# Two layers of routed experts around a state-space scan: layer 0 in two groups, and packed B and C rows

### Which function is being tuned?

```python
# layer 0, experts (tokens: 8 x 512, width 128, hidden width 512)
scores, idx = jax.lax.top_k(sigmoid(normed @ router_w.T), 2)
w = scores / (scores.sum(-1) + 1e-6)
g = shared(normed) + sum_over_the_two(w * expert(normed))
...
# layer 1, scan: B_x and C_x are 16 numbers per head and token, d is 8 wide
A_bar = jnp.exp(dt_t[..., None] * A[None, :, None, :])
h = A_bar * h + (dt_t * x_t)[..., None] * B_t[:, :, None, :]
y_t = jnp.einsum('bhdn,bhn->bhd', h, C_t)
...
# layer 1, experts
h = gelu(x @ w1[e] + b1[e]);  out = h @ w2[e] + b2[e]
```

### What was edited?

Layer 0 gets two groups of two pairs, each with its own table, and 23 + 23 blocks in place of 39. The eight later pieces of the shared expert move behind the second group. The plan before the first scan now holds 38 units in place of 53, and the states are interleaved with 1.25 halves each for 76 states and 1.5 from there, in place of mostly one. B and C rows: a compaction now makes rows for four states per feature slot, high and low part are laid into the two halves of the partitions by four transfers (`pack`), and a spread is one matmul over both. The scan's input is written to the tile `hb`, and the scan runs in place there, so B needs one PSUM bank; the bank set free becomes a second one for C. The B spread of the next state is issued ahead of the expert halves of a state.

```diff
-PAIRS = [[0, 1, 2, 3], [], [0, 1], [2, 3]]
+PAIRS = [[0, 1], [2, 3], [0, 1], [2, 3]]
...
 AT = {
-    "gather0": [22, 28, 34, 40],
-    "chain": [2, 5, 28, 34, 40, 46],
-    "route1": [4, 9, 40, 52],
-    "dt": [11, 24, 40, 56, 72, 88, 104],
-    "gather1": [76, 80, 86, 92, 113, 117, 121, 126],
-    "chain2": [82, 86, 92, 98, 117, 122, 126, 130],
+    "gap": 8,
+    "scatter": [2, 2, 1, 2],
+    "gather0": [38, 41, 46, 51],
+    "chain": [2, 6, 40, 44, 50, 56],
+    "route1": [6, 12, 50, 60],
+    "dt": [9, 22, 40, 56, 72, 88, 104],
+    "gather1": [84, 88, 92, 96, 116, 119, 122, 125],
+    "chain2": [88, 92, 96, 100, 120, 123, 126, 129],
     "single": 4,
 }
-PACE = "1" * 8 + "0" * 14 + "1" * 48 + "1211" * 9 + "1" * 40
+PACE = "1211" * 19 + "1212" * 20
...
     begin(0)
...
-    upto(2 * ENDS[0])
-    halves(2)
-    take(ENDS[0])
-
+    begin(1)
+    upto(2 * ENDS[0] + 2)
     go(*gathers(0, 0), *gathers(0, 1), ("x_load", 0), ("x_load", 1))
-    halves(6)
+    halves(AT["gap"])
...
         go(("scan", t))
         if t > 0:
             go(("m", t - 1), ("sum", t - 1))
+        if t + 1 < B * NS:
+            go(("spread_b", t + 1))
         halves(int(PACE[t]))
         if at[0] == 2 * limit[0]:
             half()
         go(("spread_c", t))
-        if t + 2 < B * NS:
-            go(("spread_b", t + 2))
         if t + 1 < B * NS:
             go(("bx", t + 1))
...
-    PB, PC = [psum(f"PB{i}") for i in range(2)], psum("PC")
+    PB, PC = psum("PB"), [psum(f"PC{i}") for i in range(2)]
...
+        def pack(b, s):
+            sp.wait_ge(gm_taken, GM_USE["set", b, s] + 1)
+            if b >= 1:
+                sp.wait_ge(c_done if s >= 2 else b_done, (b - 1) * NS + HALF * (s % 2 + 1))
+            for h in range(2):
+                for k in range(2):
+                    sp.dma_start(bc[k * P // 2:(k + 1) * P // 2, 2 * s + h, :].bitcast(F32),
+                                 hl[h * P // 2:(h + 1) * P // 2, k, :].bitcast(F32)).then_inc(packed[s], 16)
...
         def spread(n, s, bank, done):
-            pe.matmul(bank[:, :], pick[:, n % HALF, :], bch[:, s, :], start=True, stop=False)
-            pe.matmul(bank[:, :], pick[:, n % HALF, :], bcl[:, s, :], start=False, stop=True).then_inc(done, 1)
+            pe.matmul(bank[:, :], pick[:, n % SET, :], bc[:, s, :], start=True, stop=True).then_inc(done, 1)
 
         def spread_b(t):
             b, n = divmod(t, NS)
             if n % HALF == 0:
-                pe.wait_ge(gm_taken, GM_USE["set", b, n // HALF] + 1)
-            if t >= 2:
-                pe.wait_ge(scan_made, t - 1)
-            spread(n, n // HALF, PB[t % 2], b_done)
+                pe.wait_ge(packed[n // HALF], 64 * (b + 1))
+            if t >= 1:
+                pe.wait_ge(bx_made, t)
+            spread(n, n // SET, PB, b_done)
 
         def spread_c(t):
             b, n = divmod(t, NS)
             if n % HALF == 0:
-                pe.wait_ge(gm_taken, GM_USE["set", b, 2 + n // HALF] + 1)
-            if t >= 1:
-                pe.wait_ge(m_made, t)
-            spread(n, 2 + n // HALF, PC, c_done)
+                pe.wait_ge(packed[2 + n // HALF], 64 * (b + 1))
+            if t >= 2:
+                pe.wait_ge(m_made, t - 1)
+            spread(n, (NS + n) // SET, PC[t % 2], c_done)
...
         def set_high(b, s):
             act.wait_ge(gm_done, GM_USE["set", b, s] + 1)
-            if b >= 1:
-                done = c_done if s >= 2 else b_done
-                act.wait_ge(done, (b - 1) * NS + HALF * (s % 2 + 1))
-            act.activation(bch[:, s, :], GM[:, :], ACT.Identity).then_inc(set_hi, 1)
+            if GM_SETS[b, s]:
+                before = next(k for k in GM_SETS if GM_SETS[k] == GM_SETS[b, s] - 1)
+                act.wait_ge(packed[before[1]], 64 * (before[0] + 1))
+            act.activation(hl[:, 0, :], GM[:, :], ACT.Identity).then_inc(set_hi, 1)
...
         def state_in(t):
             b = t // NS
             dve.wait_ge(b_done, t + 1)
             dve.wait_ge(u_made, b + 1)
-            dve.tensor_tensor(PB[t % 2][:, :], u[b % 2][:, :], PB[t % 2][:, :], ALU.mult).then_inc(bx_made, 1)
+            if t > HST:
+                dve.wait_ge(y_sum, sums_to(t - HST))
+            dve.tensor_tensor(hb[t % HST][:, :], u[b % 2][:, :], PB[:, :], ALU.mult).then_inc(bx_made, 1)
 
         def state_scan(t):
             dve.wait_ge(bx_made, t + 1)
             dve.wait_ge(abar_made, t + 1)
-            if t > HST:
-                dve.wait_ge(y_sum, sums_to(t - HST))
-            dve.tensor_tensor_scan(hb[t % HST][:, :], abar[:, t % AST, :], PB[t % 2][:, :], 0.0,
+            dve.tensor_tensor_scan(hb[t % HST][:, :], abar[:, t % AST, :], hb[t % HST][:, :], 0.0,
                                    ALU.mult, ALU.add).then_inc(scan_made, 1)
```

More of the change, by code:

```diff
@@ L14 @@
 WROW = 2 * C * P + C + P
-NS, HALF = 16, 8
+NS, HALF, SET = 16, 8, 4
 LN_EPS, RMS_EPS, SUM_EPS, TEMP = 1e-5, 1e-8, 1e-6, 0.9
@@ L22, in units @@
     for o in range(4):
-        if o < 2:
-            out += [("shared", *divmod(i, 2)) for i in (range(LEAD) if o == 0 else range(LEAD, 2 * B))]
+        shared = {0: range(LEAD), 2: range(LEAD, 2 * B)}.get(o, ())
+        out += [("shared", *divmod(i, 2)) for i in shared]
         out += [("block", o, k) for k in range(BLOCKS[o])]
@@ L44 @@
 ORD = {m: i for i, m in enumerate(m for m, u in enumerate(UNITS) if u[0] == "block")}
-ENDS = [LEAD + BLOCKS[0], 16 + sum(BLOCKS[0:2]), 16 + sum(BLOCKS[0:3]), 16 + sum(BLOCKS)]
+ENDS = [LEAD + BLOCKS[0]] + [2 * B + sum(BLOCKS[:o + 1]) for o in (1, 2, 3)]
 def plan():
@@ L101, in begin @@
     def begin(o):
-        limit[0] = ENDS[o] + (2 * B - LEAD if o == 0 else 0)
+        limit[0] = ENDS[o]
         ahead(at[0] // 2)
@@ L116, in plan @@
     halves(2)
-    go(("rank", 0, 0), ("place", 0, 0), *scatters(0, 0)[0:3], ("logits", 1), ("xT", 0), ("stats", 2), ("power", 2),
-       *scatters(0, 0)[3:], ("xT", 1), ("route", 1), ("rank", 0, 1), ("place", 0, 1), ("norm", 1), ("load", 3))
+    go(("rank", 0, 0), ("place", 0, 0), *scatters(0, 0)[0:3], ("logits", 1), *scatters(0, 0)[3:], ("route", 1))
     halves(1)
+    go(("rank", 0, 1), ("place", 0, 1), *scatters(0, 1), ("open", 0, 0), ("xT", 0), ("stats", 2), ("power", 2), ("xT", 1), ("norm", 1), ("load", 3))
     for stages in (
[L121 to L124, removed]
+            [*mix(0)], [("r_in", 0)], [("v_in", 0), ("stats", 3), ("power", 3)], [*mix(1)], [("xT", 2), ("r_in", 1)],
+            [("v_in", 1)], [("weight", 0), ("yslot", 0, 0)], [("weight", 1), *mix(2)], [("r_in", 2)], [("v_in", 2), ("xT", 3)]):
         go(*stages)
@@ L127, in plan @@
     upto(2 * LEAD)
-    go(("rank", 0, 3), ("place", 0, 3), *scatters(0, 3), ("open", 0, 0), ("r_in", 3), ("v_in", 3), ("xT", 4), *mix(4), ("xT", 5),
-       ("r_in", 4), ("norm", 3), ("v_in", 4), *mix(5), ("xT", 6), ("r_in", 5))
     begin(0)
-    for stages in ([("v_in", 5), ("xT", 7), *mix(6)], [("r_in", 6)], [("v_in", 6)], [*mix(7)], [("r_in", 7)], [("v_in", 7)],
-                   [("weight", 0), ("yslot", 0, 0)], [("weight", 1)], [("weight", 2)], [("weight", 3)]):
+    for stages in (
+            [*mix(3)], [("rows", 2), ("nT", 4)], [("norm", 2), ("nT", 5), ("r_in", 3)], [("v_in", 3)], [("logits", 2)], [("route", 2)],
+            [("rank", 0, 2), ("place", 0, 2), *scatters(0, 2)], [("xT", 4)], [*mix(4)], [("r_in", 4)], [("v_in", 4), ("rows", 3)],
+            [("nT", 6), ("xT", 5)], [("nT", 7)], [("logits", 3)], [("route", 3)],
+            [("rank", 0, 3), ("place", 0, 3), *scatters(0, 3)], [("norm", 3)], [("open", 0, 1)], [*mix(5)], [("r_in", 5)],
+            [("v_in", 5), ("xT", 6)], [*mix(6)], [("r_in", 6)], [("v_in", 6), ("xT", 7)], [*mix(7)], [("r_in", 7)], [("v_in", 7)],
+            [("weight", 2)], [("weight", 3)], [("yslot", 0, 1)]):
         go(*stages)
-        halves(2)
-    upto(2 * ENDS[0])
-    halves(2)
-    take(ENDS[0])
+        halves(1)
+    begin(1)
+    upto(2 * ENDS[0] + 2)
     go(*gathers(0, 0), *gathers(0, 1), ("x_load", 0), ("x_load", 1))
-    halves(6)
+    halves(AT["gap"])
     go(("weigh_a", 0), ("weigh_b", 0), ("tanh", 0), ("early", 0), ("x1", 0), ("power1", 0), *gathers(0, 2))
@@ L145, in plan @@
     go(("dtu", 0), ("lo", 0, 0), ("abar", 0, 2), ("set", 0, 2))
-    go(("weigh_a", 1), ("lo", 0, 2), ("spread_b", 0), ("spread_b", 1), ("bx", 0), ("abar", 2, 4), ("weigh_b", 1), *gathers(0, 3))
+    go(("weigh_a", 1), ("lo", 0, 2), ("spread_b", 0), ("bx", 0), ("abar", 2, 4), ("weigh_b", 1), *gathers(0, 3))
     def chain(b):
@@ L181, in step_sizes @@
     def step_sizes(b):
-        put(max(AT["dt"][b - 1], turned[b]),
-            [[("dt", b)], [("soft", b), ("set", b, 0)], [("lo", b, 0)], [("set", b, 2), ("dtu", b)], [("lo", b, 2)]])
+        stages = [[("dt", b)], [("soft", b), ("set", b, 0)], [("lo", b, 0)], [("set", b, 2), ("dtu", b)], [("lo", b, 2)]]
+        if b == 2:
+            stages = stages[0:2] + [stages[2] + stages[3] + stages[4]]
+        t = put(max(AT["dt"][b - 1], turned[b]), stages)
```

(69 more changed lines are left out.)

### What did one profiled run look like?

How to read it: one execution, slowest core, us unless ns; L and a number is a source line. 1 busy time by engine, 2 the same in 40 slices (tenths; PEclk the granted TensorE clock), 3 DMA queues, 4 the chain that set the end, 5 groups by cost and what they waited for, 6 DMA issues and landing times.

```text
span 988.7 us, 13309 instructions
## 1 busy us (share of the span) xinstructions
PE 720.1 (73%) x3772; PEld 591.9 (60%) x3772; DVE 616.5 (62%) x1383; ACT 460.3 (47%) x957; POOL 437.3 (44%) x405
## 2 busy tenths in 40 slices
PE   3877639999996666584359688986999879886321
PEld 3766528999995444353147577765777657763210
DVE  5645424411111499867657689686786997987884
ACT  1424115555553661512426573572585684773112
POOL 2566630000005643645755532655546645335772
PEclk9789559999998796665679868898999998999555
DMA  5201243777752110101144333333545454421112
GB/s 149 70 38 43 82 138 115 239 234 223 236 179 70 51 36 21 41 14 56 62 144 141 100 109 99 111 112 107 163 142 167 133 153 131 155 73 32 28 45 66
DMA packets 73694, 106.51 MB, mean 108 GB/s; under 512 B 9875, under 2 KB 58517, under 8 KB 73622
## 3 DMA queue, kind: packets, MB, share of 16 engines
q1 hardware_dynamic: 41618, 72.20, 24.0%
q0 software_dynamic: 8192, 16.79, 5.4%
q10 hardware_dynamic: 23812, 16.68, 5.2%
HBM read 78.37 MB, written 27.26 MB: 107 GB/s over the span
## 4 chain that ended last, share of the span: by engine, by line
PE 34%; POOL 21%; issue 19%; DVE 15%; ACT 6%; DMA 2%; SPq 1%; ACTq 1%; DVEq 0%; POOLq 0%
PE PH L601 12%; PE PY L611 11%; POOL rows_in L991 11%; POOL y L1024 4%; POOL abar L1013 3%; ACT abar L863 2%; DVE hb L1294 2%; POOL xin L1013 2%; DVE hb L1284 2%; PE GX L526 1%; PE PC L633 1%; DVE PB L1277 1%; DVE st L1057 1%; PE GM L630 1%; PE PC L634 1%
## 5 line engine op out<-in xcount | busy, mean ns | idle before, releaser
L1024 POOL TENSOR_TENSOR y<-y,hb 128x512 f32<-128x512 f32 x120 | 154.7, 1289 | 153.6 <-DVE hb L1294 150.9
L783 ACT ACTIVATE hid<-PH,wst 128x256 f32<-128x256 f32 x340 | 140.6, 471 | 128.0 <-PE PH L601 126.2
L601 PE MATMUL PH<-xgT,wst 128*128 128x256 f32 x680 | 173.6, 401 | 6.8 <-ACT xgT L769 6.7
L611 PEld LDWEIGHTS PY<-wst,hid 128*128 128x128 f32 x1360 | 166.4, 197 | 10.9 <-issue 7.8
L611 PE MATMUL PY<-wst,hid 128*128 128x128 f32 x1360 | 170.2, 280 | 0.8 <-DVE yb L1221 0.8
L633 PE MATMUL PC<-bch,pick 128*128 128x512 f32 x128 | 75.5, 590 | 127.6 <-DVE hb L1294 127.2
L991 POOL DMA_INDIRECT rows_in<-xr,slot x128 | 128.0, 1000 | 83.4 <-issue 65.6
L1284 DVE TENSOR_TENSOR_SCAN hb<-abar,PB 128x512 f32<-128x512 f32 x128 | 155.3, 1213 | 9.7 <-POOL y L1024 8.5
L601 PEld LDWEIGHTS PH<-xgT,wst 128*128 128x128 f32 x680 | 132.8, 202 | 32.0 <-issue 14.4
L1221 DVE TENSOR_TENSOR yb<-PY,wst 128x256 f32<-128x256 f32 x85 | 35.8, 421 | 140.8 <-PE PY L611 140.7
L633 PEld LDWEIGHTS PC<-bch,pick 128*128 128x128 f32 x128 | 28.5, 223 | 155.4 <-DVE hb L1294 126.8
(11 more groups left out here) (198 smaller groups left out, 1167.8 us busy)
## 6 DMA issues: line engine op xcount, KB each, us to landing
wst<-in_ew SPq DMA_DIRECT2D x85, 578.0 KB, 4.0
xg<-rows_in SPq DMA_DIRECT2D x85, 128.0 KB, 3.1
rows_out<-yb ACTq DMA_DIRECT2D x85, 128.0 KB, 3.2
rows_in<-zero SPq DMA_DIRECT2D x27, 128.0 KB, 1.7
rows_in<-xr,slot POOLq DMA_INDIRECT x128, 2.2
xres<-in_x ACTq DMA_DIRECT2D x8, 256.0 KB, 2.9
x<-xres ACTq DMA_DIRECT2D x8, 256.0 KB, 2.3
xf<-x SPq DMA_DIRECT2D x8, 256.0 KB, 4.0
```

The costliest lines, as they stand in the source:

```text
L601: last = pe.matmul(PH[h][:, i * BLOCK:(i + 1) * BLOCK], w_first(w, 2 * h + i), x, start=True, stop=True)
L611: last = pe.matmul(PY[:, j * P:(j + 1) * P], hid[m % 2][c][:, j * P:(j + 1) * P], w_second(w, c), start=c == 0, stop=c == C - 1)
L783: last = act.activation(hid[m % 2][c][:, :], PH[h][:, i * BLOCK:(i + 1) * BLOCK], ACT.Relu if layer0(m) or m not in ORD else ACT.Gelu, bia ...
L1024: pool.tensor_tensor(y[b % 2][:, :], y[b % 2][:, :], hb[t % HST][:, :], ALU.add).then_inc(y_sum, 1)
```

### How fast was the old version?

| what | value |
|---|---|
| median of 3 runs | 989.76 us (989.15 to 995.64) |
| the profiled execution's own time | 990.79 us |
| its span in the trace | 988.7 us |
| mean granted TensorE clock | 0.83 |
| TensorE matmul busy | 720.1 us (73%) |
| VectorE busy | 616.5 us (62%) |
| ScalarE busy | 460.3 us (47%) |
| GpSimd busy | 437.3 us (44%) |
| first and last scan start | 346.0 us, 952.2 us |
| chain that ended last, by engine | PE 34%, POOL 21%, issue 19%, DVE 15%, ACT 6% |

### What happened to the run time?

Change in run time: -3.1%.

The changed kernel takes 959.69 us (median of 4 runs, 958.58 to 960.95) against 989.45 us for the kernel before on the same chip: a ratio of 0.9687, 95% interval 0.9655 to 0.9719. It is faster by 3.1%, 30 us where 91 us were forecast; the time lies above the stated range of 855 to 955 us.

What follows compares the result with a forecast made beforehand. TensorE was taken to set the pace up to the first scan, then two limits to alternate, with VectorE at 87% capping later states. 989.76 less 56 (earlier scans) less 35 (scan stage) gave about 899 us, range 855 to 955.

Steps and rivals of the forecast that it cites:

- The earlier first scan: Before the first scan: 15 fewer expert units of 3.73 us let the scans start 56 us earlier.
- The scan stage: From first scan to last: a gain put at 35 us.
- TensorE's load in the scan stage falls by about 35 us.: Scan stage: 22 more units add some 82 us of TensorE, packed rows remove 117 us of matmuls.
- The 117 us: Scan stage: packed rows remove one of two matmuls per spread, 58.7 and 57.9 us, together 117 us.
- The 82 us: Scan stage: TensorE time of 22 more expert units, 15 moved and 7 from the second group.
- That TensorE time is kernel time: Scan stage: the 35 us fall in TensorE's load was put down as a 35 us gain in time.
- VectorE's load hardly moves.: Scan stage: 1213 ns per scan and two multiplications stay, 22 short evictions added; at 87% VectorE caps later states' gain.
- Units that fill idle time: Early scan stage: the added units fill TensorE's idle time, with TensorE busy 60% between 400 and 550 us.
- The second C bank and the early B spread take waits between the two engines away.: Scan stage: waits between TensorE and VectorE go away; no separate size given.
- The way to a slower kernel that was named: Latency-bound early states and packing transfers: 38 states 2 us longer each, start 15 us; near 1010 us; slower 0.08.

### Why was the prediction right in direction and wrong in size?

The main cause of the measured outcome is the split of layer 0 into two groups, with its plan: alone, it took the kernel to 937.5 us, 0.9458 of the time before (0.9424 to 0.9493), because the first scan starts at 269.6 us in place of 346.0 us. The rest of the change gives part of that back: with everything in it the time is 959.7 us, and that rest alone, on one group, made the kernel slower, 1026.0 us or 1.0345 of before.

- **The earlier first scan (forecast 56 us): right, and undersized.** It comes 72.0 us earlier in the changed kernel. The sum counted 15 expert units at 3.73 us and they still take that. It left out that TensorE had stood waiting for the scatter of the last two pairs: between 100 and 150 us it was busy for 25.78 us before and 45.31 us after, and 13.5 us of its idle time there was a wait for rows of the table, which is gone after. That this is where the other 16 us come from was read from the traces; no run isolates it.

- **The scan stage (forecast 35 us shorter): wrong.** From the first scan to the last it is 38.5 us longer, 644.7 us in place of 606.2 us. This 73.5 us error, less the 16 us of the point above, is nearly all of the miss of 61 us. The steps of the argument that failed are these.

- **"TensorE's load in the scan stage falls by about 35 us."** The sum set 82 us for 22 added expert units against 117 us for the matmuls that packing removes. The load rose, from 443.4 to 463.2 us of busy time: the new plan alone added 57.0 us (443.4 to 500.4 us, at a granted clock of 0.89 in place of 0.83), and packing took only 37.2 us off that (two kernels with two groups that differ by the packed rows, and the mask and weight layout that goes with them). The 117 us was the term that was mis-sized, in two ways. First, it adds up durations that overlap: with two groups alone a spread matmul is listed with 0.39 us where the next one starts 0.23 us after it. Counted from each start to the next, the matmuls in question took 78.5 us in the scan stage before, where their durations add up to 114.7 us, and 71.1 us with two groups alone. The 82 us, from 3.73 us between units, was counted from start to start; set against 78.5 us it leaves no fall at all. Second, the matmuls that stayed took 34.1 us more without them, 463.4 in place of 429.3 us, as the granted clock of the stage went from 0.89 to 0.83. The other way round, 256 matmuls more made the busy time 37.7 us longer, at a clock of 0.94. That the clock is what made the others longer is read from these three kernels; no run held it fixed.

- **That TensorE time is kernel time.** In the stage neither TensorE (73%) nor VectorE (79%) was near full before; states wait on one another across engines. Adding 37.7 us of matmul work lengthened the stage by 15.9 us and the kernel by 22.1 us; removing 37.2 us by packing made the kernel 10.1 us slower (947.7 against 937.5 us). Packing needs four transfers per set of rows, TensorE waited 2.3 and 2.4 us for them around the first scan, ScalarE waited 41.5 us in all for the one staging tile to be read, and the first 24 states took 119.0 us in place of 108.0 us, at a granted clock of 0.79 in place of 1.00 in the first eight. The 104 states after them took 4.8 us less. Whether the transfers, the staging tile or the lower clock costs the time is open.

- **"VectorE's load hardly moves."** The instructions stayed, but not their length. With the scan's input moved from PSUM to SBUF both its inputs are in SBUF, and a scan that begins while GpSimd adds in SBUF is held up: 33 of 44 such scans were long, against none of 41 before (the 11 others began beside a small add or in the last 0.07 us of one), and the scans together went from 155.3 to 176.3 us. With the input put back to PSUM (and the banks with it) they took 155.2 us and the kernel 950.1 us in place of 959.7 us; so scans in place and the bank exchange together cost 9.6 us (about 13 us by the ratios to the kernel before on either chip). How much of it is the banks, no run separates.

- **Units that fill idle time.** The forecast let the 22 units added to the stage fill TensorE's idle time for nothing. With two groups alone, scans and spreads untouched, the stage grew by 22.0 us while VectorE was busy 3.7 us less: its waits for expert outputs (33.4 to 52.9 us for the routed experts) and for gathered rows (12.0 to 39.7 us) grew. The rows of the second group are now computed and gathered inside the stage. That these two waits are the cause was read from the trace; no run took them away.

- **"The second C bank and the early B spread take waits between the two engines away."** They moved them. VectorE's wait for the C spread fell from 24.8 to 7.6 us and one of 22.1 us for the B spread took its place; TensorE's largest wait, for VectorE, was 126.0 us in total ahead of C and became 94.3 us ahead of B. The place of the B spread alone made no measurable difference (950.1 against 947.7 us, with intervals that overlap).

- **The way to a slower kernel that was named** (latency of early states and of the packing transfers) was partly at work: with packing the first scan came 1.9 us later and the first 24 states took 11 us more, where 15 us at the start and 76 us in 38 states had been the price.

In sum, by first scan and stage: two groups -76.4 and +22.0 us; packed rows +1.9 and +6.2 us; the B spread's place +4.3 and +3.5 us in the profiled executions, which the timed runs don't confirm; scans in place with the bank exchange -1.8 and +6.8 us. Together -72.0 and +38.5 us.

### What carries over to other kernels?

A change that bundles a structural gain with three local ones has to be priced part by part: here the split alone gave 52 us, and the parts that were to pay for it took 22 us back. Price matmuls from one start to the next, not by their listed durations, which overlap: 114.7 us of durations in the scan stage were 78.5 us of TensorE. Even that is not what is won when the engine is not the only limit and its granted clock moves: taking them away was worth 37 us of busy time and none of the kernel's. And before an operand of a VectorE instruction is moved from PSUM to SBUF, look at what GpSimd does beside it.

### What did the runs show of the hardware that was not expected?

A `tensor_tensor_scan` with both inputs in SBUF is held up by a GpSimd add beside it for as long as the add still runs: 1.88 us in place of 1.21 us for a scan that began 0.49 us into an add of 1.29 us. In all 33 such scans the end came 1.08 to 1.09 us after the add's. With one input in PSUM none of 41 scans was.

The granted TensorE clock of the scan stage was higher in the kernels that gave TensorE more matmuls to do. With the same two groups and plan it was 0.83 with one matmul per spread (463.2 us of busy time in 634.4 us), 0.89 with two (500.4 us in 628.2 us) and 0.94 with three (538.1 us in 644.1 us). A value between is a mix of the two levels, 1.2 and 2.4 GHz: with one matmul per spread, a spread of B took 0.40 us and the next one, which began 5.6 us later, 0.63 us, with a wait of 2.80 us for VectorE between them, and the granted clock was 1.00 from 281.0 to 284.0 us, around the short one, and 0.50 from 286.6 to 288.0 us, around the long one.
